# A two-layer decoder in one kernel: the turns of its second half in a new order on all engines

### Which function is being tuned?

```python
x = _layernorm(x + _L1_attn_ref(x, ...))          # selective scan: in-projection (u, z), conv of 4 taps,
                                                  # x_proj -> dt, B, C; softplus(dt)
def step(h, inp):                                 # 16 states for each of 512 channels
    u_t, d_t, b_t, c_t = inp
    dA = jnp.exp(d_t[..., None] * A)
    h = dA * h + (d_t * u_t)[..., None] * b_t[:, None, :]
    y = jnp.einsum('bdn,bn->bd', h, c_t)
    return (h, y)
...
y = _selective_scan(...); y = y * jax.nn.silu(z_branch); return y @ out_proj_w.T

x = _layernorm(x + _L1_xattn_ref(x, ctx_1024, ...))   # 16 heads of 16, 77 keys
x = _layernorm(x + _L1_ffn_ref(x, ...))               # MLP of four layers, 1,024 wide inside:
h = jax.nn.silu(_tlin(x, w1_w, w1_s)) * _tlin(x, w2_w, w2_s)
h = jax.nn.gelu(_tlin(h, h1_w, h1_s), approximate=False)
h = jax.nn.gelu(_tlin(h, h2_w, h2_s), approximate=False)
return _tlin(h, w3_w, w3_s)
```

### What was edited?

The order of each engine's program in a turn is changed, and the ring's plan with it; the products and their sizes stay the same.

- TensorE: the turn begins with `z0` and the scan's output product, then `c0`; `c1` moves behind the query, `c2` and `c3` lie between the first scores and the transposes of their probabilities, `d0` and `d1` between the second scores and theirs, `d2` behind these transposes; `d3` moves between `x_proj` and `dt_proj`, and `fo` behind the transposes for the MLP.
- VectorE and GpSimd: the scan steps are spread in another way around the other work; `rows_kept` and `step_sizes` come before later work. ScalarE's order follows; it takes `z0` after the bank `mo` is filled.
- Sync queue: the last B and C rows of a turn are asked for before the keys and values; in the stage ahead of turn 1 each spread of rows is asked for one place sooner among the pairs of tiles, and the weights `x1_Wo`, `f_w1` and `f_w2` later.

The diff, cut to its core (ring plan, sync queue, GpSimd, VectorE, TensorE, and the first part of ScalarE's turn):

```diff
-                         ("left out", None, 1)]
-                for j in range(NP):
-                    plan += [(f"a{j}", "act", 1), (f"b{j}", "dve", 1)]
-                return make_ring(tag, plan + [("left out", None, 1)], 4, RING, base, turns, after)
+                left = [("left out", None, 1)]
+                plan = [("z0", s, 1), ("mo", "dve", 1), ("c0", p, 1), ("xTq", "act", 1), ("z1", s, 1), ("xq", "act", 1), ("c1", p, 1)] + left
+                plan += [("s0_0", "dve", 2), ("s0_1", "dve", 2), ("xTm", n, 1), ("c2", p, 1), ("x0", n, 1), ("c3", p, 1)]
+                plan += [(f"pT0_{g}", "act", 1) for g in range(3)] + [("x1", n, 1), ("pv0", "act", 1)] + left
+                plan += [("s1_0", "dve", 2), ("s1_1", "dve", 2), ("d0", p, 1), ("d1", p, 1)]
+                plan += [(f"pT1_{g}", "act", 1) for g in range(3)] + [("d2", p, 1), ("pv1", "act", 1), ("ao", "dve", 1), ("xd", n and "dve", 1)]
+                plan += [("d3", p, 1), ("dt0", n, 1), ("dt1", n, 1), ("xT2", "act", 1), ("fo", p and "dve", 1)]
+                up = [(f"{g}{j}", r, 1) for j in range(NP) for g, r in (("a", "act"), ("b", "dve"))]
+                plan += up[:3] + left + up[3:7] + left + up[7:] + left * 2
+                return make_ring(tag, plan, 4, RING, base, turns, after)
...
+                    bc_spread(it, NST // 2 - 1)
                     b = it // CPB + BATCH if isinstance(it, int) else sp.snap(it // CPB + BATCH)
                     SY["oaT"].wait(sp, c, 1)
                     load_kv(sp, b, s_kv_b)
-                    bc_spread(it, NST // 2 - 1)
...
-                for n in ("x1_Wq", "m_out", "x1_Wo", "f_w1", "f_w2"):
+                for n in ("x1_Wq", "m_out"):
                     weight(n)
                 keep_pos(NCH - 1)
                 bc_spread(0, 2)
+                bc_spread(0, 3)
                 Q = PAIRS
                 table_made(1)
                 tiles_in(Q + 0)
                 tiles_in(Q + 1)
-                bc_spread(0, 3)
+                bc_spread(0, 4)
                 tiles_in(Q + 2)
                 tiles_in(Q + 3)
-                bc_spread(0, 4)
                 load_kv(sp, BATCH, s_kv_b)
+                bc_spread(0, 5)
                 tiles_out(Q + 0)
                 tiles_in(Q + 4)
-                bc_spread(0, 5)
+                weight("x1_Wo")
+                bc_spread(0, 6)
                 tiles_out(Q + 1)
                 tiles_in(Q + 5)
+                weight("f_w1")
                 tiles_out(Q + 2)
                 tiles_in(Q + 6)
-                bc_spread(0, 6)
+                bc_spread(0, 7)
                 tiles_out(Q + 3)
                 tiles_in(Q + 7)
-                bc_spread(0, 7)
+                weight("f_w2")
                 tiles_out(Q + 4)
                 tiles_out(Q + 5)
                 bc_first(1)
...
-                        states(it, range(0, 2))
+                        project(it, 0)
                     M.ln_pool(pool, c, 1, eps=eps)
                     if scan:
+                        add_state(it, 0)
                         gather_again(it, pos_r if nxt else pos_i)
-                        states(it, range(2, 3))
+                        states(it, range(1, 3))
                     attn_residual(c)
                     if scan:
-                        states(it, range(3, 6))
-                        project(it, 6)
+                        states(it, range(3, 5))
+                        project(it, 5)
                     Y.scale_pool(pool, c, 0)
                     if scan:
-                        add_state(it, 6)
-                        states(it, range(7, 9))
-                        project(it, 9)
+                        add_state(it, 5)
+                        states(it, range(6, 10))
+                        project(it, 10)
                     Y.scale_pool(pool, c, 1)
                     if scan:
-                        add_state(it, 9)
-                        states(it, range(10, 11))
-                        project(it, 11)
+                        add_state(it, 10)
+                        states(it, range(11, 13))
                     Y.ln_pool(pool, c, 1, eps=eps)
                     if scan:
-                        add_state(it, 11)
-                        states(it, range(12, 15))
...
                     gate_y(c)
                     if scan:
-                        states(it, range(0, 2))
+                        states(it, range(0, 1))
                     scan_out(c)
                     if scan:
-                        states(it, range(2, 3))
+                        states(it, range(1, 2))
                     scan_norm(c)
                     if scan:
-                        states(it, range(3, 6))
+                        states(it, range(2, 5))
                     centre(c, 0)
                     if scan:
-                        states(it, range(6, 7))
+                        states(it, range(5, 6))
                     sums(c, 0)
                     if scan:
-                        states(it, range(7, 9))
+                        states(it, range(6, 10))
                     centre(c, 1)
                     if scan:
-                        states(it, range(9, 10))
+                        states(it, range(10, 11))
                     sums(c, 1)
-                    if scan:
-                        states(it, range(10, 11))
                     if nxt:
                         conv(it + 1, Y.ring, c)
                     if scan:
-                        states(it, range(11, 12))
+                        states(it, range(11, 13))
                     cross_out_1(c)
                     if scan:
-                        states(it, range(12, 13))
+                        states(it, range(13, 14))
                     cross_norm_1(c)
-                    if scan:
-                        states(it, range(13, 14))
                     if nxt:
                         rows_kept(it + 1, Y.ring, c)
                     if scan:
-                        states(it, range(14, 15))
+                        states(it, range(14, NST))
+                    if nxt:
+                        step_sizes(it + 1)
                     if prev:
                         mlp_out(c - 1, c)
-                    if scan:
-                        states(it, range(15, NST))
-                    if prev:
                         mlp_norm(c - 1)
...
                 def turn(it, prev=True, scan=True, nxt=True):
                     c = it - 1
+                    if scan:
+                        inner(it, Y.ring, c, "z", KI // MPB, [0])
+                    scan_out(c)
                     if prev:
                         hidden1(c - 1, c, 0)
-                    scan_out(c)
-                    if prev:
-                        hidden1(c - 1, c, 1)
-                    if scan:
-                        inner(it, Y.ring, c, "z", KI // MPB, [0])
                     cross_begin_1(c)
                     if scan:
                         inner(it, Y.ring, c, "z", KI // MPB, [1])
                     query_1(c)
                     if prev:
-                        hidden1(c - 1, c, 2)
+                        hidden1(c - 1, c, 1)
                     keys_wait(c)
                     Y.scores_pe(pe, c, 0)
                     if nxt:
                         scan_begin(it + 1, Y.ring, c)
                     if prev:
+                        hidden1(c - 1, c, 2)
+                    if nxt:
+                        inner(it + 1, Y.ring, c, "x", 0, [0])
+                    if prev:
                         hidden1(c - 1, c, 3)
-                    if nxt:
-                        inner(it + 1, Y.ring, c, "x", 0, [0])
                     Y.turn_pe(pe, c, 0)
                     if nxt:
                         inner(it + 1, Y.ring, c, "x", 0, [1])
@@ -2438,21 +2431,21 @@
                     Y.scores_pe(pe, c, 1)
                     if prev:
                         hidden2(c - 1, c, 0)
+                        hidden2(c - 1, c, 1)
                     Y.turn_pe(pe, c, 1)
                     if prev:
-                        hidden2(c - 1, c, 1)
+                        hidden2(c - 1, c, 2)
                     Y.mix_pe(pe, c, 1)
                     cross_out_1(c)
-                    if prev:
-                        hidden2(c - 1, c, 2)
-                        hidden2(c - 1, c, 3)
                     if nxt:
                         x_proj(it + 1, Y.ring, c)
                     if prev:
-                        mlp_out(c - 1, c)
+                        hidden2(c - 1, c, 3)
                     if nxt:
                         dt_proj(it + 1, Y.ring, c)
                     mlp_begin(c)
+                    if prev:
+                        mlp_out(c - 1, c)
                     gate_up(c, range(NP))
...
-                    if prev:
-                        scale_in(c, "c", h1, "v_s3", [0])
-                    if scan:
+                        Y.ring.filled(act, c, "mo")
```

(107 more changed lines are left out.)

3 lines of the change are left out of this document (removed).

### What does the profiler show before the change?

How to read it: one execution, slowest core, us unless ns; L and a number is a source line. 1 busy time by engine, 2 the same in 40 slices (tenths; PEclk the granted TensorE clock), 3 DMA queues, 4 the chain that set the end, 5 groups by cost and what they waited for, 6 DMA issues and landing times. The chain is left out here.

```text
span 1852.4 us, 24695 instructions
## 1 busy us (share of the span) xinstructions
PE 1571.0 (85%) x7408; PEld 1324.4 (71%) x7408; DVE 1149.6 (62%) x2108; ACT 841.3 (45%) x1694; POOL 864.4 (47%) x638
## 2 busy tenths in 40 slices
PE   6999999989898766535689979989889899799987
PEld 5888888878787555424577867867777778677876
DVE  3466465464646576788777887786876778752210
ACT  2343334343443444444646656556556556442321
POOL 1112112112122266487796686776876856850000
PEclk9999999999999976777899999989999999899999
DMA  6502202232310325323411211211102112110000
GB/s 248 216 10 63 60 8 63 60 100 43 87 19 20 95 65 159 103 65 119 156 52 26 53 45 28 56 28 49 45 20 53 45 31 48 40 21 1 1 6 6
DMA packets 81594, 111.82 MB, mean 60 GB/s; under 512 B 39597, under 2 KB 53217, under 8 KB 78321
## 3 DMA queue, kind: packets, MB, share of 16 engines
q1 hardware_dynamic: 78352, 95.14, 18.7%
q10 hardware_dynamic: 864, 9.47, 1.2%
q0 software_dynamic: 2304, 6.32, 1.2%
HBM read 82.65 MB, written 28.25 MB: 60 GB/s over the span
## 5 line engine op out<-in xcount | busy, mean ns | idle before, releaser
L301 PE MATMUL psum<-h,sb_f_h 128*128 128x256 f32 x2048 | 460.1, 384 | 23.1 <-ACT h L1905 10.1
L301 PEld LDWEIGHTS psum<-h,sb_f_h 128*128 128x128 f32 x2048 | 393.0, 193 | 84.7 <-DVE xmlp_p L405 10.3
L1100 POOL TENSOR_TENSOR hc<-hs,cs 128x1024 f32<-128x1024 f32 x128 | 302.0, 2359 | 185.1 <-DVE hs L1457 171.7
L1457 DVE TENSOR_TENSOR_SCAN hs<-hs,h_carry,psum 128x256 f32<-128x256 f32 x512 | 340.5, 727 | 30.5 <-ACT hs L1867 16.2
L1105 POOL TENSOR_TENSOR y<-y,hc 128x1024 f32<-128x1024 f32 x128 | 305.2, 2385 | 26.9 <-issue 26.9
L1867 ACT ACTIVATE hs<-dt,sb_v_alog 128x256 f32<-128x256 f32 x512 | 216.3, 496 | 17.3 <-POOL hc L1100 7.2
L1452 DVE TENSOR_TENSOR psum<-psum,bs 128x1024 f32<-128x1024 f32 x128 | 156.8, 1225 | 53.6 <-DMA bs<-bc_dram 44.4
L1898 ACT ACTIVATE h<-psum,sb_v_s 128x256 f32<-128x256 f32 x128 | 53.7, 470 | 255.6 <-PE psum L301 254.9
L301 PE MATMUL psum<-xmlp_xT,sb_f_w 128*128 128x256 f32 x512 | 124.2, 407 | 10.4 <-ACTq L290 8.2
L301 PEld LDWEIGHTS psum<-xmlp_xT,sb_f_w 128*128 128x128 f32 x512 | 104.6, 206 | 28.8 <-ACT xmlp_xT L284 7.2
L353 PE MATMUL psum<-ident,xmlp_p 128*128 128x128 f32 (+1 forms) x160 | 33.8, 362 | 61.4 <-POOL xmlp_p L433 61.0
(11 more groups left out here) (262 smaller groups left out, 2898.6 us busy)
## 6 DMA issues: line engine op xcount, KB each, us to landing
bs<-bc_dram SPq DMA_DIRECT2D x64, 256.0 KB, 3.5
cs<-bc_dram SPq DMA_DIRECT2D x64, 256.0 KB, 4.2
we<-in_e_W SPq DMA_DIRECT2D x32, 384.0 KB, 3.7
rows_dram<-we ACTq DMA_DIRECT2D x6, 1542.0 KB, 11.2
rows_dram<-we SPq DMA_DIRECT2D x8, 1156.5 KB, 7.8
sb_f_h<-in_f_h SPq DMA_DIRECT2D x16, 512.0 KB, 6.8
xg<-rows_dram SPq DMA_DIRECT2D x32, 128.5 KB, 3.0
rows_dram<-xo SPq DMA_DIRECT2D x32, 128.0 KB, 2.5
```

The costliest lines, as they stand in the source:

```text
L301: last = pe.matmul(ps[:, j * CH:(j + 1) * CH], w[:, k, m * P:(m + 1) * P], rhs[:, k, :], start=k == 0, stop=k == kt - 1)
L1100: SM["hc"].by(pool.tensor_tensor(out=hc[:], in0=hs[:, n % HS], in1=cs[:, k % 2, n % 2].unsqueeze(1).to_broadcast([P, KI, CH]), op=ALU.mult))
L1457: ins = dve.tensor_tensor_scan(h[:, j, :], h[:, j, :], b_n[:, j, :], h_carry[:, j, n:n + 1], ALU.mult, ALU.add)
```

### What were the times without the change?

| | before |
|---|---|
| time, median of 3 runs | 1854.01 us (1852.38 to 1854.16) |
| the profiled execution's own time | 1854.11 us |
| its span in the profile | 1852.4 us |
| TensorE matmul busy | 1571.0 us (85%) |
| VectorE busy | 1149.6 us (62%) |
| ScalarE busy | 841.3 us (45%) |
| GpSimd busy | 864.4 us (47%) |
| mean granted TensorE clock | 0.931 |

### What was predicted before the run?

The tensor engine was taken to set the pace, busy 113.32 of 126 us a turn. Net gains of about 9 us in five turns (45), plus 6 in turn 7, gave 1803 us, range 1787 to 1832.

### What happened to the run time?

The edit saved 2.5% of the run time.

| | before | after |
|---|---|---|
| time, median of 4 runs each | 1853.20 us | 1806.82 us (1803.78 to 1809.33) |
| ratio | 1 | 0.975 (95% interval 0.9733 to 0.9766) |
| the profiled execution's own time | 1854.11 us | 1806.67 us |
| its span | 1852.4 us | 1804.9 us |
| mean granted TensorE clock | 0.931 | 0.943 |

A forecast was written before the change was run, and what follows sets the result against it.

The forecast's parts named there:

- Sums and scaling come at about the same time as before: On Vector, the state steps around the softmax are moved so that its sums and scaling keep about their old times.
- The B rows ahead of pairs work on Vector, not on the bound: nothing counted: Asking for B rows sooner helps Vector, which does not set the pace, so no gain was counted.
- Both softmax waits vanish, with most of the slow stretches: about 8 us: At both transposes of the probabilities, waits of 3.50 and 3.09 us and most slow matmul time go: about 8 us.
- 12.68 us a turn is all that an order can win while the products stay the same: In steady turns, the tensor engine's idle time, 12.68 us of 126, is the most a new order can win.
- Nine us a turn, five times 45: In the five loop turns, the net gain after give-backs is about 9 us each, 45 together.
- the slow stretch: Behind the first transposes' wait, eight matmuls take 3.58 us instead of 1.89 at a sunken clock: 1.7 us more.
- the give-back foreseen: The scan's output product, coming sooner, waits 0.9 us for Vector's gating; another microsecond is allowed for the norm behind it.
- The way to a slower kernel that was named: Scan steps held by Pool and softmax lock into a new wait over 10 us a turn: about 1865 us; slower 0.05.
- Turn 7: Turn 7 has the same waits as the steady turns and wins 6 us more.

### Why the prediction held, and where its steps missed

The prediction was 1803 us (1787 to 1832), by a sum of 9 us in each of five loop turns and 6 in turn 7; 1806.82 was measured. That more products inside the softmax take away its waits was right. The steps on VectorE's times, on the B rows and on the bound missed, and that the total came out near is in part luck: two misses of some 3 us cancel in each steady turn, and gains that were not counted partly make up for turns that gained less.

- **The main cause.** A loop turn fell from 126.2 to 117.8 us, because the tensor engine has two inner MLP products to do while each softmax is made, and because VectorE and the sync queue deliver in time for that in the new order. With one product of each pair taken out of the softmax again, the kernel took 1.009 of the time before, where the whole change takes 0.975; the tensor engine then waits 7.29 us a turn for VectorE to free the second scores' banks. With these moves alone, on the kernel before, it took 1.0019: the waits of 3.50 and 3.09 us went, and 6.46 us came in ahead, where the tensor engine waited for VectorE to free the first scores' banks. With the single line put back that issues the last B and C rows behind the keys and values, the changed kernel took 1.0205; that line, with the rest of the sync queue's new order, gained nothing on the kernel before (1.0009). So the products and the line are shown to be needed, and the moves to need more than themselves. That this is VectorE's new spread of the scan steps is read from the traces, and was not run by itself: VectorE takes the first scores 31.4 us behind its gating (its first work of a turn) before and with the moves alone, and 25.1 us in the changed kernel, 6.3 us sooner, close to the 6.46 us.
- **"Sums and scaling come at about the same time as before" on VectorE** missed. Counted from the gating, the first sums start at 33.2 us instead of 39.5, the second at 59.9 instead of 63.2. Where VectorE kept its old times, the moves gained nothing (1.0019).
- **"The B rows ahead of pairs work on Vector, not on the bound: nothing counted"** failed, by omission. It was true of the loop turns in the old order. In the new one VectorE asks for the rows 10 us behind the start of the attention's output product, and what lets this product start, ScalarE's last output of the attention, also lets 20 loads of keys and values go, whose issue took 18 us; with the rows behind them VectorE waited 12.5 to 12.8 us in each loop turn, and a turn took 131 to 132 us. The new place of one line keeps 4.5% of the time before, more than the whole change gains. The row that could have told it was there before: a wait of 4.2 us of VectorE for B rows in a turn, with idle time behind it to spare. The Trainium skill ("DMA: Bandwidth & Descriptors", "Anatomy of one DMA — SWDGE (gpsimd) path") says that DMA engines do not wait on semaphores and that any such wait happens on the issuing sequencer ahead of dispatch; the trace with the line put back agrees: the rows' buffer was free at 1388.4 us, and they were issued at 1413.25, behind the queue's wait for the attention's output (to 1395.14) and 18 us of issues.
- **Both softmax waits vanish, with most of the slow stretches: about 8 us.** Right. The first wait went from 3.50 us to nothing, the second from 3.09 to 0.8 or nothing, and eight matmuls behind the first from 3.58 to 1.99 us.
- **"12.68 us a turn is all that an order can win while the products stay the same"** failed as a bound, though no more than that was won: of the 8.4 us, only 3.5 were idle time; the other part is busy time (113.6 to 108.6 us for as many matmuls), as the granted clock rose from 0.96 to 1.00. The sum itself had counted 1.7 us of it, beside its own bound. The matmuls behind the second transposes and the gate and up products behind a wait of 1.20 us had run slowly too (8.12 and 15.75 us, against 7.07 and 14.24 after). The granted clock was 0.50 in the stretch of 3.58 us behind the wait of 3.50, and 1.00 in that of 1.99 behind none. The Trainium skill ("TensorE: Matmul & The Clock Gate", "Part 1: The HAM clock gate") calls the half clock of 1.2 GHz the default and says that activity releases it to 2.4; the trace agrees.
- **Nine us a turn, five times 45.** The terms add up to 8.7, of which 7.0 are idle time and 1.7 the slow stretch; a steady turn won 8.4, but 3.5 and 5.0: the near hit is two errors that cancel. Idle time fell less, although the give-back foreseen was about right (1.19 us for the scan's output product, 0.65 for the norm, against 0.9 and 1). Not foreseen were 2.10 us ahead of the first products of the second inner layer (1.14 before), 0.94 ahead of the second scores, 1.56 in the gate and up products, and the 0.8 us left at the second transposes. That the 2.10 us are VectorE coming late to the second scores was shown by giving it the scores one scan step sooner: the wait fell to 0.41 us, but the kernel took 0.9895 of the time before, since in the loop another wait of 5.35 us arose; in turn 7, where it did not arise, the turn fell from 116.0 to 109.3 us. The way to a slower kernel that was named, scan steps and softmax locking into a new wait of over 10 us a turn, did not come about; it stayed at these 2.10 us.
- **The five loop turns together** won 35.2, not 45, since the first of them won only 1.4 us (126.5 to 125.2 by the gatings). At the entry of the loop the tensor engine waits 5.62 us, 2.75 before, and its first 24 matmuls then take 8.52 us instead of the 5.61 of a steady turn; why the wait at the entry grew stays open.
- **The opening** was not counted and won 7.3 us. Of these 3.1 lie ahead of turn 1's gating, where VectorE's waits for B rows (5.70 and 8.09 us before) fell to a single one of 4.19, and 4.2 in turn 1. What part is the rows' stays open: the sync queue's order alone gained nothing on the kernel before, and over all the traces the changed opening reaches that gating at 796.5 to 802.5 us, the old one at 799.6 to 805.1.
- **Turn 7 and the end.** Turn 7 won 8.1 instead of 6; there VectorE's wait for B rows (7.42 us) did stand partly on the path, as the sync queue's new order alone won 2.5 us in it. Turn 8 with the end lost 3.1, where nothing was forecast: turn 8 has no `z` product to begin with, so the scan's output product waits 2.47 us for the gating and takes 5.36 us instead of 3.62.

What was not tried: each of the other moves alone (the turn beginning with the `z` product, `fo` behind the MLP's transposes, VectorE's and GpSimd's new spread alone).

### What carries over to other kernels?

When in-order engines share a turn, a move on the engine that bounds it pays only as far as the others deliver at the new moment: before counting a removed wait, follow the producer (here VectorE's place for the scores) and ask what it waits for in the new order. A wait on an engine with idle time to spare is not free of cost once that idle time is planned away: check what stands ahead of every transfer in its queue, and how long the issue of those takes. And on the tensor engine a removed wait can return more than its length, since the matmuls behind it no longer run at the lower clock (here 1.6 us on top of 3.50). Not every slow stretch costs its length, though, where a wait behind it can take it up: behind the 2.10 us the same 64 matmuls took 14.08 us in some loop turns and 15.77 in others, and the turn took 117.8 either way.

### What did the hardware show?

In a loop turn twenty small loads of keys and values took 18 us to issue on the sync queue (6.01 us for eight, 11.85 for twelve, so 0.75 and 0.99 us each), where one B or C row spread took 0.32 to 0.43 us. A turn with as many matmuls, 521 or 522 in the records, was busy for 108.6 us at a granted clock of 1.00 and for 114.9 at 0.92 (a turn of the kernel with one line put back):

```profile
1314.82:1446.93 132.11, 114.89 (x521) 96.04 (x520) 96.36 (x153) 74.68 (x152) 91.28 (x51) 0.92 0.16 39
```

ScalarE shows what a fixed order costs: its output of the attention stood behind a carry of 0.30 us that waited 5.65 us for another engine. The Trainium skill ("PSUM — Partial Sum Buffer", "Engine vs sequencer instructions") calls the queues of ScalarE, VectorE and GpSimd strict FIFO; this trace agrees.
